# Graph attention on one core: the attention weights of all heads turned by TensorE instead of by DMA

## The chip, the cores and the metric

One core of a Trainium2 chip. The metric is the device time of one execution in microseconds (us).

## The reference

```python
h = relu(layernorm(x))                       # x: 2048 x 256
ht = (h @ W).reshape(N, 4, 256)              # W: 256 x 1024, four heads of 256
src, dst = ht . a_src, ht . a_dst            # per head and node
e = leaky_relu(src[:, :, None] + dst[:, None, :], 0.01) + adj[None]   # 4 x 2048 x 2048
att = softmax(e, axis=-1)
out = x + (att @ ht).mean(over heads)
```

All arrays are float32. `adj` is 2048 x 2048.

## The kernel before

The 2048 nodes are 16 tiles (`TILES`) of 128 rows, and a step is a pair (t, h) of tile and head, 64 in all. Every float32 operand of a matmul is split into two float16 parts, a high one (a scaled copy) and a low one (what the copy lost), and a product is three passes: high x high, high x low, low x high.

Ahead of the steps, the kernel normalises x, turns h, multiplies it by W (`h_times_w`, 12 matmuls of 512 columns to a tile, results in one of the two halves of the PSUM tensor `tp`, split by `hi_ht` on ScalarE and `lo_ht` on VectorE into `ht`), and computes src and dst. The last seven of the sixteen products overlap with the first steps of the attention.

For a step (t, h) the work is:
- `leaky` (ScalarE, Prelu) writes e[:, h, :], 128 x 2048, from `dst_rows` and a column of src. `scores` (VectorE) adds the rows of adj and takes the negated maximum of each row. `exp` (ScalarE) makes the weights and their row sums.
- The weights stand with their rows on the partitions and must be turned, to serve as the stationary operand of the sum over neighbours. This is done in one of two ways. *By rows* (`by_rows`: heads 0 to 2 of every tile, and head 3 of every third tile; 53 steps): `hi_rows` (ScalarE, for head 0 VectorE) and `lo_rows` (VectorE) write the two float16 parts into one of three slots of `rows16`, and SP's queue turns each with a DMA transpose into `wt` (`turn`). *On TensorE* (head 3 of the other tiles; 11 steps): `transpose_head` turns the float32 weights in 16 transposes of 128 x 128, eight to each half of `tp`, and `hi_head` (ScalarE) and `lo_head` (VectorE) split each half from PSUM into `wt`.
- `weighted_sum` (TensorE): 16 chunks x 3 passes = 48 matmuls of 256 columns into `f_ps`.
- `output` (VectorE) scales by the reciprocal of the row sum (`invert_sums`, once per tile) and adds to `x_out`; SP stores a tile after its fourth head.

`tp` has two halves, used in turn by "groups" (0 to 15 the products, then two for each turned head). A transpose into a half waits until `lo_of_group` says that the half was split. Every engine runs its list in the order written out by hand; SP's list mixes `turn`, `store`, `load_x` and `load_adj`. `e` holds one buffer per head, so `leaky(t, h)` waits until the weights of (t - 1, h) have been read.

Of the kernel before, what the change touches and what calls it, by code (L numbers as in the profile page):

```python
# [12 lines left out]
P = 128  # L13
# [15 lines left out]
def gat_layer(nc, x, adj, W, a, out):  # L29
# [6 lines left out]
    ROW_SLOTS = 3  # L36
# [5 lines left out]
    TURN_INC = 2 * 16  # L42
    assert HEADS == 4 and KC == 2 and D == F and N == 2048

    def by_rows(t, h):

        return h < HEADS - 1 or t % 3 == 2

    row_heads = [(t, h) for t in range(TILES) for h in range(HEADS) if by_rows(t, h)]

    def slot(t, h):
        return row_heads.index((t, h)) % ROW_SLOTS

    def turn_count(t, h):

        return row_heads.index((t, h)) // ROW_SLOTS + 1

    ctx = ExitStack()
    with ctx:
# [12 lines left out]
        rows16 = sb("rows16", [P, ROW_SLOTS, 2, N], F16)  # L72
# [22 lines left out]
        def two_heads(h):  # L95
# [9 lines left out]
        a_sb = rows16[:, 0].rearrange("p x n -> p (x n)").bitcast(F32).rearrange("p (h s d) -> p h s d", h=HEADS, s=2)  # L105
        hT16_places = [rows16[:, h].rearrange("p x n -> p (x n)").rearrange("p (b x k j) -> p b x k j", b=2, x=2, k=KC)
# [46 lines left out]
        hi_of_rows, lo_of_rows, turned = [  # L153
            [sem(f"{what}{u}") for u in range(ROW_SLOTS)] for what in ("hi_of_rows", "lo_of_rows", "turned")]
# [16 lines left out]
        def heads_before(t, h):  # L171

            return HEADS * t + h

        def weights(t, h):

            return wt[:, h]

        def group(t, half):

            return TILES + 2 * sum(not by_rows(s, HEADS - 1) for s in range(t)) + half

        def half_head(t, part, half):
            return weights(t, HEADS - 1)[:, part, HALF * half:HALF * (half + 1)].rearrange("p c i -> p (c i)")
# [9 lines left out]
        def _(sp):  # L194
# [8 lines left out]
            def store(t):  # L203
                sp.wait_ge(acc_step, HEADS * (t + 1))
                sp.dma_start(out[bass.ts(t, P), :], x_out[:, t % 2, :]).then_inc(out_written[t % 2], 16)

            def turn(t, h):
                wait(sp, sums_done, heads_before(t - 1, h) + 1)
                for part, halves in enumerate((hi_of_rows, lo_of_rows)):
                    sp.wait_ge(halves[slot(t, h)], turn_count(t, h))  # L210
                    sp.dma_start_transpose(weights(t, h)[:, part], rows16[:, slot(t, h), part]).then_inc(  # L211
                        turned[slot(t, h)], 16)
# [18 lines left out]
            for h in range(HEADS):  # L231
                sp.dma_start(dst_rows[:, h, :], dst_dram[h:h + 1, :].to_broadcast([P, N])).then_inc(dst_spread[h], 16)
            for t in range(TILES):
                if t > 0 and by_rows(t - 1, HEADS - 1):
                    turn(t - 1, HEADS - 1)
                turn(t, 0)
                if t >= 2:
                    store(t - 2)
                turn(t, 1)
                if t >= 2:  # L240
                    load_x(t)
                if t == 0:
                    sp.wait_ge(group_in_tp, TILES)
                    load_adj(1)
                turn(t, 2)
                if t + 2 < TILES:
                    load_adj(t + 2)
            if by_rows(TILES - 1, HEADS - 1):
                turn(TILES - 1, HEADS - 1)
            store(TILES - 2)  # L250
            store(TILES - 1)
# [11 lines left out]
        def _(pe):  # L263
# [54 lines left out]
            def transpose_half(t, half):  # L318
                g = group(t, half)
                pe.wait_ge(exp_done, HEADS * (t + 1))  # L320
                pe.wait_ge(lo_of_group, g - 1)
                for b in range(HALF):
                    c = HALF * half + b
                    last = pe.transpose(tp[:, g % 2, b * P:(b + 1) * P], e[:, HEADS - 1, c * P:(c + 1) * P],  # L324
                                        ident[:, :])
                last.then_inc(group_in_tp, 1)

            def transpose_head(t):
                transpose_half(t, 0)
                transpose_half(t, 1)  # L330

            def weighted_sum(t, h):
                if t == 0:
                    pe.wait_ge(src_ready, 1)
                else:
                    pe.wait_ge(acc_step, heads_before(t - 1, h) + 1)
                if by_rows(t, h):
                    pe.wait_ge(turned[slot(t, h)], TURN_INC * turn_count(t, h))
                for c in range(TILES):
                    if t == 0 and h == 0:  # L340
                        pe.wait_ge(lo_of_group, c + 1)
                    if not by_rows(t, h) and c % HALF == 0:
                        pe.wait_ge(lo_of_group, group(t, c // HALF) + 1)
                    for w_part, ht_part in ((0, 0), (0, 1), (1, 0)):
                        last = pe.matmul(f_ps[:, h, 0:D], weights(t, h)[:, w_part, c, :],  # L345
                                         ht[:, ht_part, c, h * D:(h + 1) * D],
                                         start=(c == 0 and w_part == ht_part == 0),
                                         stop=(c == TILES - 1 and w_part == 1))
# [34 lines left out]
            weighted_sum(0, 0)  # L383
            weighted_sum(0, 1)
            transpose_head(0)
            weighted_sum(0, 2)
            weighted_sum(0, 3)
            for t in range(1, TILES):
                weighted_sum(t, 0)
                if not by_rows(t, HEADS - 1):  # L390
                    transpose_head(t)
                for h in range(1, HEADS):
                    weighted_sum(t, h)

        @block.scalar
        def _(act):
# [36 lines left out]
            def leaky(t, h):  # L433
# [5 lines left out]
                elif by_rows(t - 1, h):  # L439
                    act.wait_ge(lo_of_rows[slot(t - 1, h)], turn_count(t - 1, h))  # L440
                else:
                    act.wait_ge(group_in_tp, group(t, 0))
# [11 lines left out]
            def hi_head(t):  # L454
                wait(act, sums_done, heads_before(t - 1, HEADS - 1) + 1)
                for half in range(2):
                    g = group(t, half)
                    act.wait_ge(group_in_tp, g + 1)
                    nc.scalar.activation(half_head(t, 0, half), tp[:, g % 2, :], ACT.Copy,  # L459
                                         scale=W_SCALE).then_inc(hi_of_group, 1)  # L460

            def hi_rows(t, h):
                act.wait_ge(exp_done, HEADS * t + h + 1)
                wait(act, turned[slot(t, h)], TURN_INC * (turn_count(t, h) - 1))
                if t == 0 and h == 2:
                    act.wait_ge(group_in_tp, TILES)
                nc.scalar.activation(rows16[:, slot(t, h), 0], e[:, h, :], ACT.Copy, scale=W_SCALE).then_inc(  # L467
                    hi_of_rows[slot(t, h)], 1)
# [38 lines left out]
            hi_rows(0, 0)  # L507
# [4 lines left out]
            hi_ht(13)  # L512
            hi_rows(0, 1)
            exp(0, 2)
            hi_ht(14)
            leaky(0, 3)
            hi_rows(0, 2)
            hi_ht(15)
            leaky(1, 0)
            exp(0, 3)  # L520
            for t in range(1, TILES):
                if by_rows(t - 1, HEADS - 1):
                    hi_rows(t - 1, HEADS - 1)
                leaky(t, 1)
                exp(t, 0)
                if t == 1:
                    leaky(t, 2)
                if not by_rows(t - 1, HEADS - 1):
                    hi_head(t - 1)
                if t > 1:  # L530
                    leaky(t, 2)
                exp(t, 1)
                hi_rows(t, 1)
                leaky(t, 3)
                exp(t, 2)
                hi_rows(t, 2)
                if t + 1 < TILES:
                    leaky(t + 1, 0)
                exp(t, 3)
            if by_rows(TILES - 1, HEADS - 1):  # L540
                hi_rows(TILES - 1, HEADS - 1)
            else:
                hi_head(TILES - 1)

        @block.vector
        def _(dve):
# [100 lines left out]
            def lo_head(t):  # L647
                for half in range(2):
                    g = group(t, half)
                    dve.wait_ge(hi_of_group, g + 1)  # L650
                    nc.vector.scalar_tensor_tensor(half_head(t, 1, half), tp[:, g % 2, :], W_SCALE,  # L651
                                                   half_head(t, 0, half), ALU.mult, ALU.subtract).then_inc(
                                                       lo_of_group, 1)

            def hi_rows(t, h):
                dve.wait_ge(exp_done, HEADS * t + h + 1)
                wait(dve, turned[slot(t, h)], TURN_INC * (turn_count(t, h) - 1))
                nc.vector.tensor_scalar(rows16[:, slot(t, h), 0], e[:, h, :], W_SCALE, None, ALU.mult).then_inc(  # L658
                    hi_of_rows[slot(t, h)], 1)

            def lo_rows(t, h):
                u = slot(t, h)
# [116 lines left out]
```

## Time and profile before

| | us |
|---|---|
| median of 3 runs | 445.27 |
| lowest, highest | 441.3, 447.7 |
| profiled execution | 442.51 |
| its span, first to last instruction | 440.7 |

The profile is of the one profiled execution; its times start with the span. Engines: PE is TensorE's matmuls and PEld its weight loads, DVE VectorE, ACT ScalarE, POOL GpSimd, SPq the queue of SyncE, which only issues DMAs. L12 is line 12 of the kernel.

### The profile page before, as it was taken

To read this page: it belongs to the slowest core of one execution; us is meant where nothing else is said; L and a number is where in the kernel's file an instruction comes from. 1 tells how busy PE (TensorE), PEld (TensorE's weight loads), DVE (VectorE), ACT (ScalarE), POOL (GpSimd) and SP (SyncE) were. 2 spreads that over 40 slices of the span, in tenths; PEclk is the share of its full clock that TensorE was granted. 3 is DMA by queue.
4 is the path that set the end of the run, shared out by engine and by line. 5 is a ranking of instruction groups with operands and counts; after the bars stand their busy time and mean duration, and the time that the engine had idled before them with its cause. 6 is when DMAs were issued, how large, how long until landed. Compare 5 with 4: busy or idle time off the path is not lost.

```text
span 440.7 us, 8443 instructions
## 1 busy us (share of the span) xinstructions
PE 421.0 (96%) x3584; PEld 352.9 (80%) x3584; DVE 380.7 (86%) x431; ACT 378.8 (86%) x306; POOL 0.7 (0%) x6
## 2 busy tenths in 40 slices
PE   7889988799999999999999998999998899999997
PEld 6544435699888989888989887989887788988896
DVE  3997489899999999999989899998989979999820
ACT  5466799899999999999898999898999889899610
POOL 0000000000000000000000000000000000000000
PEclk9999999899999999999999999999999999999999
DMA  8600659999999999999999999999999999999950
GB/s 266 237 0 3 271 159 156 271 169 217 180 232 205 194 231 196 248 207 219 186 227 211 234 188 233 208 225 191 216 198 240 186 217 187 241 206 194 198 103 12
DMA packets 230742, 85.53 MB, mean 194 GB/s; under 512 B 221601, under 2 KB 227745, under 8 KB 228017
## 3 DMA queue, kind: packets, MB, share of 16 engines
q1 hardware_dynamic: 230560, 84.98, 94.4%
q8 instruction: 28, 0.46, 0.4%
q14 instruction: 10, 0.07, 0.0%
q10 hardware_dynamic: 144, 0.01, 0.0%
HBM read 27.27 MB, written 2.13 MB: 67 GB/s over the span
## 4 chain that ended last, share of the span: by engine, by line
PE 80%; DMA 7%; DVE 6%; ACT 5%; SPq 1%; issue 0%
PE f_ps L345 71%; DMA wt<-rows 5%; PE tp L324 4%; PE tp L312 4%; DMA wt<-in_x_dram 2%; ACT ht L431 2%; ACT e L451 1%; ACT e L443 1%; PE f_ps L288 1%; DVE ht L616 1%; DVE stats L561 1%; SPq L211 1%; ACT rows L467 1%; DVE e L600 1%; DVE e L644 1%; DVE adj_sb L592 1%
## 5 line engine op out<-in xcount | busy, mean ns | idle before, releaser
L345 PE MATMUL f_ps<-ht,wt 128*128 128x256 f16 x3072 | 340.1, 273 | 7.8 <-DMA wt<-rows 5.5
L345 PEld LDWEIGHTS f_ps<-ht,wt 128*128 128x128 f16 x3072 | 300.9, 98 | 45.2 <-issue 4.2
L644 DVE CUSTOM_DVE_ANT_0 e<-e,adj_sb 128x2048 f32<-128x2048 f32 x64 | 146.2, 2284 | 4.6 <-ACT e L443 1.9
L664 DVE SCALAR_TENSOR_TENSOR rows<-e,rows 128x2048 f16<-128x2048 f32 x53 | 121.4, 2291 | 16.4 <-ACT rows L467 15.6
L451 ACT ACTIVATE e<-e,neg_max 128x2048 f32<-128x2048 f32 x64 | 127.5, 1992 | 1.2 <-DVE neg_max L644 1.2
L443 ACT ACTIVATE e<-dst_rows,src_col 128x2048 f32<-128x2048 f32 x64 | 127.5, 1992 | 0.6 <-DMA dst_rows<-dst_dram 0.6
L467 ACT ACTIVATE rows<-e 128x2048 f16<-128x2048 f32 x38 | 72.6, 1912 | 2.7 <-DMA wt<-rows 1.4
L312 PE MATMUL tp<-adj_sb,rows 128*128 128x512 f16 x192 | 43.3, 379 | 6.1 <-DVE ht L616 5.2
L312 PEld LDWEIGHTS tp<-adj_sb,rows 128*128 128x128 f16 x192 | 17.9, 98 | 30.0 <-DVE ht L616 8.7
L684 DVE SCALAR_TENSOR_TENSOR x_out<-f_ps,row_inv,x_out 128x256 f32<-128x256 f32 x64 | 30.6, 478 | 12.1 <-PE f_ps L345 11.8
L459 ACT ACTIVATE wt<-tp 128x1024 f16<-128x1024 f32 x22 | 21.3, 1018 | 19.7 <-PE tp L324 19.7
L651 DVE SCALAR_TENSOR_TENSOR wt<-tp,wt 128x1024 f16<-128x1024 f32 x22 | 25.9, 1217 | 6.5 <-ACT wt L459 6.5
L431 ACT ACTIVATE ht<-tp 128x1024 f16<-128x1024 f32 x16 | 16.3, 1021 | 11.7 <-PE tp L312 11.5
L616 DVE SCALAR_TENSOR_TENSOR ht<-tp,ht 128x1024 f16<-128x1024 f32 x16 | 19.5, 1221 | 7.0 <-ACT ht L431 6.9
L324 PE MATMUL tp<-ident,e 128*128 128x128 f32 x176 | 21.0, 273 | 0.0
L324 PEld LDWEIGHTS tp<-ident,e 128*128 128x128 f32 x176 | 19.6, 140 | 0.1
L658 DVE TENSOR_SCALAR rows<-e 128x2048 f16<-128x2048 f32 x15 | 18.3, 1222 | 0.0
L451 ACT ACTIVATION_READ_ACCUMULATOR e<-e,neg_max 128x1 f32 x64 | 12.1, 190 | 0.0
L561 DVE BATCH_NORM_STATS2 stats<-wt 128x6 f32<-128x256 f32 x16 | 5.7, 414 | 6.7 <-DMA wt<-in_x_dram 6.7
L356 PE MATMUL tp<-ident 128*128 128x256 f16 x66 | 9.8, 320 | 1.5 <-POOL ident L259 1.5
L356 PEld LDWEIGHTS tp<-ident 128*128 128x128 f16 x66 | 7.5, 115 | 3.3 <-POOL ident L259 1.5
L405 ACT ACTIVATE wt<-wt,shift,rstd 128x256 f32<-128x256 f32 x16 | 8.3, 588 | 0.2 <-DVE shift L579 0.2
(52 smaller groups left out, 69.1 us busy)
## 6 DMA issues: line engine op xcount, KB each, us to landing
adj_sb<-in_adj_dram SPq DMA_DIRECT2D x16, 1024.0 KB, 6.4
dst_rows<-dst_dram SPq DMA_DIRECT2D x4, 1024.0 KB, 7.9
x_out<-in_x_dram SPq DMA_DIRECT2D x16, 128.0 KB, 3.0
out_dram<-x_out SPq DMA_DIRECT2D x16, 128.0 KB, 2.7
wt<-rows SPq DMA_TRANSPOSE x106, 4.9
wt<-in_x_dram SPq DMA_DIRECT2D x3, 512.0 KB, 8.6
e<-in_L_gnn_W_dram SPq DMA_DIRECT2D x2, 512.0 KB, 5.6
rows<-in_L_gnn_a_dram SPq DMA_DIRECT2D x1, 1024.0 KB, 11.4
```

The lines of the kernel that those rows point to most:

```text
L312: last = pe.matmul(tp[:, t % 2, BANK * b:BANK * (b + 1)], hT16(batch, y)[:, k, at:at + P], w16[:, z, k, BANK * b:BANK * (b + 1)], start=(y ...
L324: last = pe.transpose(tp[:, g % 2, b * P:(b + 1) * P], e[:, HEADS - 1, c * P:(c + 1) * P], ident[:, :])
L345: last = pe.matmul(f_ps[:, h, 0:D], weights(t, h)[:, w_part, c, :], ht[:, ht_part, c, h * D:(h + 1) * D], start=(c == 0 and w_part == ht_p ...
L431: nc.scalar.activation(ht[:, 0, t, :], tp[:, t % 2, :], ACT.Copy, scale=HT_SCALE).then_inc(hi_of_group, 1)
L443: nc.scalar.activation(e[:, h, :], dst_rows[:, h, :], ACT.Prelu, bias=src_col[:, HEADS * t + h:HEADS * t + h + 1], alpha=SLOPE).then_inc(l ...
L451: nc.scalar.activation(e[:, h, :], e[:, h, :], ACT.Exp, bias=neg_max[:, h:h + 1], scale=-1.0, accum_out=row_sum[:, t % 2, h:h + 1]).then_i ...
L467: nc.scalar.activation(rows16[:, slot(t, h), 0], e[:, h, :], ACT.Copy, scale=W_SCALE).then_inc(hi_of_rows[slot(t, h)], 1)
L616: nc.vector.scalar_tensor_tensor(ht[:, 1, t, :], tp[:, t % 2, :], HT_SCALE, ht[:, 0, t, :], ALU.mult, ALU.subtract).then_inc(lo_of_group, 1)
L644: nc.vector.tensor_tensor_reduce(e[:, h, :], e[:, h, :], adj_sb[:, t % 2, :], -1.0, FLT_MAX, ALU.add, ALU.min, neg_max[:, h:h + 1]).then_i ...
L651: nc.vector.scalar_tensor_tensor(half_head(t, 1, half), tp[:, g % 2, :], W_SCALE, half_head(t, 0, half), ALU.mult, ALU.subtract).then_inc( ...
L664: nc.vector.scalar_tensor_tensor(rows16[:, u, 1], e[:, h, :], W_SCALE, rows16[:, u, 0], ALU.mult, ALU.subtract).then_inc(lo_of_rows[u], 1)
L684: nc.vector.scalar_tensor_tensor(x_out[:, u, :], f_ps[:, h, 0:D], row_inv[:, u, h:h + 1], x_out[:, u, :], ALU.mult, ALU.add).then_inc(acc_ ...
```

## The change

All 64 steps are turned on TensorE. `transpose_head`, `hi_head` and `lo_head` take any (t, h); the row copies, their slots and the DMA transposes go. TensorE turns the weights of a step one step ahead of the sums that precede it: T(0,0), T(0,1), S(0,0), T(0,2), S(0,1), and so on. ScalarE's list becomes one round per step n: `hi_head` of n, `leaky` of n + 3, `exp` of n + 2. VectorE's: `output` of n - 2, `lo_head` of n, `scores` of n + 3, with `invert_sums` ahead of the output where h is 2. SP's list has only loads and stores. The float16 room of `rows16` stays, as `room`, for the parts of the start that were kept in it.

```diff
@@ SP @@
+            sp.wait_ge(group_in_tp, TILES)
+            load_adj(1)
             for t in range(TILES):
-                if t > 0 and by_rows(t - 1, HEADS - 1):
-                    turn(t - 1, HEADS - 1)
-                turn(t, 0)
...
                 if t + 2 < TILES:
                     load_adj(t + 2)
+                store(t)
+                if t + 2 < TILES:
+                    load_x(t + 2)
@@ TensorE @@
+            def transpose_head(t, h):
+                pe.wait_ge(exp_done, HEADS * t + h + 1)
+                for half in range(2):
+                    g = group(t, h, half)
+                    pe.wait_ge(lo_of_group, g - 1)
+                    for b in range(HALF):
+                        c = HALF * half + b
+                        last = pe.transpose(tp[:, g % 2, b * P:(b + 1) * P], e[:, h, c * P:(c + 1) * P], ident[:, :])
+                    last.then_inc(group_in_tp, 1)
...
             def weighted_sum(t, h):
...
                 for c in range(TILES):
-                    if t == 0 and h == 0:
-                        pe.wait_ge(lo_of_group, c + 1)
-                    if not by_rows(t, h) and c % HALF == 0:
-                        pe.wait_ge(lo_of_group, group(t, c // HALF) + 1)
+                    if c % HALF == 0:
+                        pe.wait_ge(lo_of_group, group(t, h, c // HALF) + 1)
...
+            turns = [u for u in order if u[1] < PE_HEADS]
+            transpose_head(0, 0)
+            for t, h in order:
+                if h < PE_HEADS and turns.index((t, h)) + 1 < len(turns):
+                    transpose_head(*turns[turns.index((t, h)) + 1])
+                weighted_sum(t, h)
@@ ScalarE @@
             leaky(0, 1)
             exp(0, 0)
             hi_ht(10)
-            hi_rows(0, 0)
             hi_ht(11)
             leaky(0, 2)
             hi_ht(12)
             exp(0, 1)
...
+            for t in range(13, TILES):
+                hi_ht(t)
+            for t in range(TILES):
+                for h in range(HEADS):
+                    hi_head(t, h)
+                    if HEADS * t + h + 3 < NH:
+                        leaky((HEADS * t + h + 3) // HEADS, (h + 3) % HEADS)
+                    if HEADS * t + h + 2 < NH:
+                        exp((HEADS * t + h + 2) // HEADS, (h + 2) % HEADS)
@@ VectorE @@
+            for t in range(10, 13):
+                lo_ht(t)
             scores(0, 2)
...
+            for t in range(13, TILES):
+                lo_ht(t)
+            for t in range(TILES):
+                for h in range(HEADS):
+                    n = HEADS * t + h
+                    if h == 2:
+                        invert_sums(t)
+                    if n >= 2:
+                        output((n - 2) // HEADS, (n - 2) % HEADS)
+                    lo_head(t, h)
+                    if n + 3 < NH:
+                        scores((n + 3) // HEADS, (n + 3) % HEADS)
+            output(TILES - 1, 2)
+            output(TILES - 1, 3)
```

## Rows read from the trace of the kernel before

**Rows 1.** The page: busy time (share of the span) of TensorE, and the DMA queue.
```profile
PE 421.0 (96%) x3584; PEld 352.9 (80%) x3584; DVE 380.7 (86%) x431; ACT 378.8 (86%) x306; POOL 0.7 (0%) x6
...
q1 hardware_dynamic: 230560, 84.98, 94.4%
```

**Rows 2.** The chain of waits in order of time: start, length, what.
```profile
80.08 7.41 PE f_ps L345 x51
87.49 1.75 PE tp L324 x16
...
106.70 42.04 PE f_ps L345 x384
200.31 5.06 DMA wt<-rows
...
422.27 15.73 PE f_ps L345 x144
```

**Rows 3.** Who waited for whom: total, times, longest.
```profile
PE f_ps L345 <- DMA wt<-rows: 5.5, 5, 1.7
```

**Rows 4.** Groups of instructions by line: busy us, mean ns, idle before.
```profile
L644 DVE CUSTOM_DVE_ANT_0 e<-e,adj_sb 128x2048 f32<-128x2048 f32 x64 | 146.2, 2284 | 4.6 <-ACT e L443 1.9
L467 ACT ACTIVATE rows<-e 128x2048 f16<-128x2048 f32 x38 | 72.6, 1912 | 2.7 <-DMA wt<-rows 1.4
L459 ACT ACTIVATE wt<-tp 128x1024 f16<-128x1024 f32 x22 | 21.3, 1018 | 19.7 <-PE tp L324 19.7
L431 ACT ACTIVATE ht<-tp 128x1024 f16<-128x1024 f32 x16 | 16.3, 1021 | 11.7 <-PE tp L312 11.5
L324 PE MATMUL tp<-ident,e 128*128 128x128 f32 x176 | 21.0, 273 | 0.0
L658 DVE TENSOR_SCALAR rows<-e 128x2048 f16<-128x2048 f32 x15 | 18.3, 1222 | 0.0
...
L644 DVE DVE_READ_ACCUMULATOR2_ANT neg_max<- 128x1 f32 x64 | 5.3, 83 | 0.0
```

**Rows 5.** Windows: length, busy time (count) of each engine, PEclk, DMA share, GB/s.
```profile
82.00:84.00 2.00, 2.00 (x11) 1.44 (x10) 2.00 (x3) 0.83 (x2) 0.00 (x0) 0.50 1.21 247
...
420.00:440.00 20.00, 17.99 (x165) 16.05 (x163) 4.20 (x6) 1.94 (x2) 0.00 (x0) 1.00 0.23 50
```

**Rows 6.** The timeline around the last products: start, length, engine, what.
```profile
56.93 2.76 PE L312 MATMUL tp<-adj_sb,rows 128*128 128x512 f16 x12 [0.83 <-DVE ht L616]
...
72.66 5.08 PE L345 MATMUL f_ps<-ht,wt 128*128 128x256 f16 x45
...
76.02 1.04 ACT L431 ACTIVATE ht<-tp 128x1024 f16<-128x1024 f32 x1
...
78.80 1.22 DVE L616 SCALAR_TENSOR_TENSOR ht<-tp,ht 128x1024 f16<-128x1024 f32 x1
```

**Rows 7.** The timeline of the end.
```profile
401.01 1.99 ACT L443 ACTIVATE e<-dst_rows,src_col 128x2048 f32<-128x2048 f32 x1
...
402.90 1.99 ACT L451 ACTIVATE e<-e,neg_max 128x2048 f32<-128x2048 f32 x1
...
405.01 1.91 ACT L467 ACTIVATE rows<-e 128x2048 f16<-128x2048 f32 x1
...
420.36 1.91 PE L324 MATMUL tp<-ident,e 128*128 128x128 f32 x16
421.50 1.94 ACT L459 ACTIVATE wt<-tp 128x1024 f16<-128x1024 f32 x2 [6.73 <-PE tp L324]
...
422.55 2.36 DVE L651 SCALAR_TENSOR_TENSOR wt<-tp,wt 128x1024 f16<-128x1024 f32 x2 [5.75 <-ACT wt L459]
...
438.03 0.48 DVE L684 SCALAR_TENSOR_TENSOR x_out<-f_ps,row_inv,x_out 128x256 f32<-128x256 f32 x1 [4.76 <-PE f_ps L345]
```

**Rows 8.** The page: DMA issues, count, size each, median us to landing.
```profile
adj_sb<-in_adj_dram SPq DMA_DIRECT2D x16, 1024.0 KB, 6.4
...
wt<-rows SPq DMA_TRANSPOSE x106, 4.9
```

More of the change, by code:

```diff
@@ L35, in gat_layer @@
     HALF = TILES // 2
-    ROW_SLOTS = 3
+    PE_HEADS = 4
     NH = HEADS * TILES
@@ L41, in gat_layer, with pe_heads, place @@
     COLS = LB * P
-    TURN_INC = 2 * 16
     assert HEADS == 4 and KC == 2 and D == F and N == 2048
[L45 to L56, printed above, removed]
+    def pe_heads():
+        for t in range(TILES):
+            yield from ((t, h) for h in range(HEADS))
+    order = list(pe_heads())
+    def place(t, h):
+        return order.index((t, h))
     ctx = ExitStack()
@@ L71, in gat_layer @@
         wt = sb("wt", [P, HEADS, 2, TILES, P], F16)
-        rows16 = sb("rows16", [P, ROW_SLOTS, 2, N], F16)
+        room = sb("room", [P, 3, 2, N], F16)
         neg_max = sb("neg_max", [P, HEADS], F32)
@@ L104, in gat_layer @@
         prod = e[:, 2:4, :].rearrange("p h n -> p (h n)").rearrange("p (c d) -> p c d", d=D)
-        a_sb = rows16[:, 0].rearrange("p x n -> p (x n)").bitcast(F32).rearrange("p (h s d) -> p h s d", h=HEADS, s=2)
-        hT16_places = [rows16[:, h].rearrange("p x n -> p (x n)").rearrange("p (b x k j) -> p b x k j", b=2, x=2, k=KC)
+        a_sb = room[:, 0].rearrange("p x n -> p (x n)").bitcast(F32).rearrange("p (h s d) -> p h s d", h=HEADS, s=2)
+        hT16_places = [room[:, h].rearrange("p x n -> p (x n)").rearrange("p (b x k j) -> p b x k j", b=2, x=2, k=KC)
                        for h in (1, 2)]
@@ L152, in gat_layer @@
         lo_of_group = sem("lo_of_group")
-        hi_of_rows, lo_of_rows, turned = [
-            [sem(f"{what}{u}") for u in range(ROW_SLOTS)] for what in ("hi_of_rows", "lo_of_rows", "turned")]
         sums_done = sem("sums_done")
@@ L169, in wait, with group, half_head @@
                 eng.wait_ge(s, count)
[L171 to L184, printed above, removed]
+        def group(t, h, half):
+            return TILES + 2 * (PE_HEADS * t + h) + half
+        def half_head(t, h, part, half):
+            return wt[:, h, part, HALF * half:HALF * (half + 1)].rearrange("p c i -> p (c i)")
         def hT16(k, part):
@@ L203, in store @@
             def store(t):
-                sp.wait_ge(acc_step, HEADS * (t + 1))
+                sp.wait_ge(acc_step, place(t, HEADS - 1) + 1)
                 sp.dma_start(out[bass.ts(t, P), :], x_out[:, t % 2, :]).then_inc(out_written[t % 2], 16)
[L207 to L212, printed above, removed]
             for tiles in (slice(0, 1), slice(1, LB)):
@@ L232, in _ @@
                 sp.dma_start(dst_rows[:, h, :], dst_dram[h:h + 1, :].to_broadcast([P, N])).then_inc(dst_spread[h], 16)
+            sp.wait_ge(group_in_tp, TILES)
+            load_adj(1)
             for t in range(TILES):
-                if t > 0 and by_rows(t - 1, HEADS - 1):
-                    turn(t - 1, HEADS - 1)
-                turn(t, 0)
[L237 to L245, printed above, removed]
                 if t + 2 < TILES:
                     load_adj(t + 2)
[L248 to L251, printed above, removed]
+                store(t)
+                if t + 2 < TILES:
+                    load_x(t + 2)
             for u in range(2):
@@ L316, in h_times_w @@
                     last.then_inc(group_in_tp, 1)
[L318 to L330, printed above, removed]
+            def transpose_head(t, h):
[7 more added lines that the diff above has]
+                    last.then_inc(group_in_tp, 1)
             def weighted_sum(t, h):
@@ L335, in weighted_sum @@
                 else:
-                    pe.wait_ge(acc_step, heads_before(t - 1, h) + 1)
-                if by_rows(t, h):
-                    pe.wait_ge(turned[slot(t, h)], TURN_INC * turn_count(t, h))
+                    pe.wait_ge(acc_step, place(t - 1, h) + 1)
                 for c in range(TILES):
-                    if t == 0 and h == 0:
-                        pe.wait_ge(lo_of_group, c + 1)
-                    if not by_rows(t, h) and c % HALF == 0:
-                        pe.wait_ge(lo_of_group, group(t, c // HALF) + 1)
+                    if c % HALF == 0:
+                        pe.wait_ge(lo_of_group, group(t, h, c // HALF) + 1)
                     for w_part, ht_part in ((0, 0), (0, 1), (1, 0)):
-                        last = pe.matmul(f_ps[:, h, 0:D], weights(t, h)[:, w_part, c, :],
+                        last = pe.matmul(f_ps[:, h, 0:D], wt[:, h, w_part, c, :],
                                          ht[:, ht_part, c, h * D:(h + 1) * D],
@@ L382, in _ @@
                 h_times_w(t, whole)
[L383 to L393, printed above, removed]
+            turns = [u for u in order if u[1] < PE_HEADS]
[4 more added lines that the diff above has]
+                weighted_sum(t, h)
         @block.scalar
@@ L452, in exp, with hi_head @@
                                      accum_out=row_sum[:, t % 2, h:h + 1]).then_inc(exp_done, 1)
-            def hi_head(t):
-                wait(act, sums_done, heads_before(t - 1, HEADS - 1) + 1)
+            def hi_head(t, h):
+                if t > 0:
+                    act.wait_ge(sums_done, place(t - 1, h) + 1)
                 for half in range(2):
-                    g = group(t, half)
+                    g = group(t, h, half)
                     act.wait_ge(group_in_tp, g + 1)
-                    nc.scalar.activation(half_head(t, 0, half), tp[:, g % 2, :], ACT.Copy,
+                    nc.scalar.activation(half_head(t, h, 0, half), tp[:, g % 2, :], ACT.Copy,
                                          scale=W_SCALE).then_inc(hi_of_group, 1)
[L462 to L468, printed above, removed]
             act.dma_start(a_part[:, :], a.rearrange("h d o -> (h d o)").rearrange("(p q) -> p q", p=P)).then_inc(
@@ L511, in _ @@
             exp(0, 1)
[L512 to L543, printed above, removed]
+            for t in range(13, TILES):
[7 more added lines that the diff above has]
+                        exp((HEADS * t + h + 2) // HEADS, (h + 2) % HEADS)
         @block.vector
@@ L645, in scores, with lo_head @@
                                                ALU.min, neg_max[:, h:h + 1]).then_inc(max_done, 1)
-            def lo_head(t):
+            def lo_head(t, h):
                 for half in range(2):
-                    g = group(t, half)
+                    g = group(t, h, half)
                     dve.wait_ge(hi_of_group, g + 1)
-                    nc.vector.scalar_tensor_tensor(half_head(t, 1, half), tp[:, g % 2, :], W_SCALE,
-                                                   half_head(t, 0, half), ALU.mult, ALU.subtract).then_inc(
+                    nc.vector.scalar_tensor_tensor(half_head(t, h, 1, half), tp[:, g % 2, :], W_SCALE,
+                                                   half_head(t, h, 0, half), ALU.mult, ALU.subtract).then_inc(
                                                        lo_of_group, 1)
[L655 to L662, printed above, removed]
-                dve.wait_ge(hi_of_rows[u], turn_count(t, h))
-                nc.vector.scalar_tensor_tensor(rows16[:, u, 1], e[:, h, :], W_SCALE, rows16[:, u, 0], ALU.mult,
-                                               ALU.subtract).then_inc(lo_of_rows[u], 1)
             def invert_sums(t):
@@ L669, in invert_sums @@
                 dve.wait_ge(exp_done, HEADS * (t + 1))
-                wait(dve, acc_step, HEADS * (t - 1))
+                if t >= 2:
+                    dve.wait_ge(acc_step, place(t - 2, HEADS - 1) + 1)
                 nc.vector.tensor_scalar(row_inv[:, u, :], row_sum[:, u, :], w_scale, HEADS * SUM_SCALE,
@@ L677, in output @@
                 u = t % 2
-                dve.wait_ge(sums_done, heads_before(t, h) + 1)
+                dve.wait_ge(sums_done, place(t, h) + 1)
                 if h == 0:
@@ L682, in output @@
                 else:
-                    dve.wait_ge(acc_step, heads_before(t, h))
+                    dve.wait_ge(acc_step, place(t, h))
                 nc.vector.scalar_tensor_tensor(x_out[:, u, :], f_ps[:, h, 0:D], row_inv[:, u, h:h + 1],
@@ L716, in _ @@
             scores(0, 1)
-            lo_ht(10)
-            lo_ht(11)
-            lo_rows(0, 0)
-            lo_ht(12)
+            for t in range(10, 13):
+                lo_ht(t)
             scores(0, 2)
-            lo_ht(13)
-            lo_rows(0, 1)
-            lo_ht(14)
-            scores(0, 3)
-            lo_rows(0, 2)
-            lo_ht(15)
-            scores(1, 0)
-            invert_sums(0)
-            for t in range(1, TILES):
-                if by_rows(t - 1, HEADS - 1):
-                    lo_rows(t - 1, HEADS - 1)
-                scores(t, 1)
-                hi_rows(t, 0)
-                lo_rows(t, 0)
-                if not by_rows(t - 1, HEADS - 1):
-                    lo_head(t - 1)
-                if t > 1:
-                    output(t - 2, 3)
-                scores(t, 2)
-                lo_rows(t, 1)
-                output(t - 1, 0)
-                scores(t, 3)
-                lo_rows(t, 2)
-                output(t - 1, 1)
-                if t + 1 < TILES:
-                    scores(t + 1, 0)
-                invert_sums(t)
-                output(t - 1, 2)
-            output(TILES - 2, 3)
-            if by_rows(TILES - 1, HEADS - 1):
-                lo_rows(TILES - 1, HEADS - 1)
-            else:
-                lo_head(TILES - 1)
-            for h in range(HEADS):
-                output(TILES - 1, h)
+            for t in range(13, TILES):
+                lo_ht(t)
+            for t in range(TILES):
+                for h in range(HEADS):
[9 more added lines that the diff above has]
+            output(TILES - 1, 3)
 _INS = ['x', 'adj', 'L0_gnn_W', 'L0_gnn_a']
```

4 lines of the change are left out of this document (1 added, 3 removed).

## The prediction

> **What bounds the kernel now.** I read the page's busy table first: TensorE is busy for 421 of 440.7 us, VectorE and ScalarE for 86% each [rows 1]. A busy TensorE need not be the bound, so the chain of waits comes next, in order of time. From 80.08 us it hardly leaves TensorE: stretches of weighted sums and short stretches of 16 transposes follow each other end to end, and a DMA transpose stands in it only four times, of which the rows show the first [rows 2]. The waits of TensorE say the same: the sums waited 5 times for the transposed weights, 5.5 us in all [rows 3]. The chain gives rates free of overlap: 384 matmuls in 42.04 us and 144 in 15.73 us, both 0.109 us each, so a head of 48 matmuls is **5.24 us**; and a head turned on TensorE (16 transposes) moves the chain on by **1.75 us** [rows 2]. The timeline has 1.91 us for one such head, and the groups 21.0 us for the eleven [rows 4, 7]; the chain's figure is what the sums behind it are delayed by, since they start a little inside the last transpose. Work on TensorE from 80.08 to 438.0 us is thus nearly gapless, and anything added to it goes into the end at full price unless it fills one of the few gaps.
>
> **The change, part by part.**
> *Transposes on TensorE.* Before, 11 of the 64 heads go there (176 transposes in all, 16 to a head [rows 4]). After, all 64 do: 53 more heads, 53 x 1.75 = **92.8 us** more work on the engine that is the chain. This operation with this shape and this engine order (16 transposes between two heads of sums) is in the trace eleven times, so its price is read, not bounded.
> At this place the Trainium skill speaks against the change. The rows show the full clock, 2.4 GHz, granted through the stretch from 420 to 440 us, which holds one turned head at 420.36 and 144 sums behind it [rows 5, 7]. "TensorE: Matmul & The Clock Gate", Part 4 (PE-mode transpose), says that transposes don't count as work for the clock gate as matmuls do. By it a kernel with a turned head in every 7 us could see the clock fall, which is rival 2; with never less than three heads of sums between two turned heads, the trace can't refute it.
> *DMA transposes.* 106 issues on SP's queue go, and with them 94% of the DMA engines' time [rows 1, 8]. What they cost the chain was the waiting, 5.5 us [rows 3]; that is all they can give back. A faster sum is not among the gifts: the last 144 sums ran with a DMA share of 0.23 in their window and took 15.73 us, 0.109 us each, as in the midst of the traffic [rows 2, 5].
> *ScalarE.* Per head after: Prelu 1.89 (401.01 to 402.90), Exp with its accumulator read 2.11 (402.90 to 405.01), both with the step to the next instruction, two copies from PSUM 1.94 [rows 7]: **5.94 us**. Before, ScalarE copied 38 heads by rows at 1.9 us and 11 from PSUM; the other 15 were VectorE's [rows 4].
> *VectorE.* Scores 2.28 + 0.08, two splits from PSUM 2.36, one output 0.48 [rows 4, 7]: **5.2 us** per head, the small reciprocals (once in four heads) aside.
> *TensorE.* 5.24 + 1.75 = **6.99 us** per head. So it has the longest list by 1.05 us over ScalarE. Lists of different lengths don't yet exclude a wait in the ring, so I walked one period. Let the transposes of head n start at 0. ScalarE's first copy can start 1.14 later (420.36 to 421.50), the splits end at 424.91, that is **4.55** [rows 7]. The transposes of head n+1 start at 6.99 and need those splits (`tp` holds only two halves), and so do the sums of head n at 8.74: 2.4 us to spare. ScalarE copies till 3.08, does Prelu of n+3 till 4.97 and Exp of n+2 till 7.08, and the next copy can't start before 8.13, so it idles 1.0. The Exp is wanted by the transposes of n+2, at 13.98. VectorE scores n+3 from about 5.1 to 7.5, then outputs n-1, whose sum ended at 6.99, and its next split is due at 9.2. `invert_sums`, ahead of an output and a split in every fourth round, waits for the Exp that ScalarE ended at 0.1 of that round: VectorE reaches it later, so nothing is queued behind it. Nothing is late in this period.
> *SP's queue.* It now holds adj loads, stores and x loads only. `store(t)` holds SP until the output of (t, 3), in VectorE's round 4t + 5; the adj load queued behind it, of tile t + 3, is read in round 4t + 9, four rounds (28 us) later, and lands in 6.4 us [rows 8]. Nothing.
> *Start.* Up to the Exp of (0, 0) and the start of product 11 at 56.93 us both kernels do the same [rows 6]. Then the lists lose the row copies and splits, and `hi_ht(15)`, `lo_ht(15)` come earlier than 76.02 and 78.80 [rows 6]. Followed with 2.76 for a product of 12 matmuls, 1.02 for its copy, 1.22 for its split [rows 4, 6] and the orders of the lists: product 12 ends at 63.4, 13 at 66.1, 14 at 68.8, 15 at 72.2; the split of 14 at 71.2, that of 15 at 74.5. The first half of head (0, 0) is turned at 73.0, its second waits for `lo_ht(15)` and is done at 75.4; its splits end at 75.7 and 77.8, and each half of head (0, 1) waits for one of them, so the sums of (0, 0) start at **78.7**. That is a new wait in place of the old one: in the kernel before, the first 45 sums ran before 77.7 and the rest from 80.08 [rows 6].
> The gap before 80.08 was followed by the lower level of the clock, 1.2 GHz (0.50 from 82 to 84 us) [rows 5], and 51 sums took 7.41 us in place of 51 x 0.109 = 5.57 [rows 2]: **1.84 us**. I take the same once, as TensorE again does little but wait and turn from 72 to 78.7; bounds 0 and twice that.
> *Tail.* The last sum ends at 438.0 and the span at 440.7 [rows 7]: 2.7 us of output and store, unchanged.
>
> **Sum.** Two turned heads lie before 78.7, so 62 remain: 78.7 + 1.84 + 64 x 5.24 (335.4) + 62 x 1.75 (108.5) + 2.7 = 527.1 us of span. The profiled execution took 442.51 for a span of 440.7, so 1.8 lies around it: **529 us**. Check from the other side: 442.5 + 92.8 - 5.5 = 529.8. The profiled run lies 2.8 below the median of the three (441.3 to 447.7). I keep 529, since part of that spread may be the DMA queue that goes; a longer side of 3 us is in the range.
>
> **Rivals.**
> *1. The ring through ScalarE binds.* ScalarE has the least to spare: 1.0 us. If its copies from PSUM or the Exp grow while TensorE writes the other half of `tp` four times as often, or semaphores in the new order add up, the period becomes ScalarE's. It decides from a ScalarE round of 6.99, 17% over the rows. At 7.5 us a head: 529 + 62 x 0.5 = 560 us. Against it: the copy from PSUM takes 1.02 us for both the products and the weights [rows 4], with matmuls running.
> *2. The clock falls.* Each fall cost 1.84 us in the row above. Once per tile of four heads: 529 + 16 x 1.84 = 558; after every turned head: 647. Against it: 1.75 of 6.99 us is transposes, and no gap in TensorE's work goes with them, while the one fall seen followed 2.3 us of standing still.
> *3. The other side: no slower than before.* The busy time of TensorE is modelled. If the 0.109 us of a sum were set by something that the DMA transposes load (weight loads held up by their writes into `wt`, say), the sums would quicken when these go. To break even, 3072 sums must give back about 87 us, 0.028 us each: the point is 0.081 us. The window with little DMA shows 0.109 [rows 2, 5]. At the breakeven it would be 443 us.
> *4. The start costs more.* If the tiles of the first head, chained half by half, run at the lower clock and ScalarE trails behind by a head, 5 to 12 us more: 534 to 541.
> *5. Some transposes hide* in gaps that the chain doesn't show: at 0.95 us each, 53 x 0.8 = 42 less, 487 us. The chain moved on by 1.75 each of the ten times it stands there (the rows show one) [rows 2], which speaks against it.
>
> **How the numbers follow.** Forecast 0.77, its own range 524 to 534; rival 4 0.09; rivals 1 and 2 0.05 and 0.05; rival 3 0.01; rival 5 0.03. The range from 520 to 545 takes in the forecast, rival 4 and small forms of rivals 1 and 2, and leaves out some 0.12. Two per cent, about what a measurement of this kernel can tell from no change, is 9 us; the forecast lies 84 above. Faster 0.01, same 0.01, slower 0.98.
>
> **What would show it.** In the changed kernel's profile: transposes x1024 with near 120 ns of engine time each; a chain of about 5.24 and 1.75 us pieces with no wait longer than 1 us after 90 us; granted clock 1.00 from 90 us on; ScalarE and VectorE busy 85% and 75% of each 6.99, idling for TensorE's transposes; DMA share under 0.3. Wrong if a window of 7 us past 90 us holds less than one head, if the clock there is under 0.95, or if sums of one head take other than 5.2 to 5.3 us.

## The result and the profile after

| us | before | after |
|---|---|---|
| median (lowest, highest) | 445.39 (441.3, 447.7), 4 runs | 527.66 (526.45, 528.47), 4 runs |
| profiled execution | 442.51 | 527.36 |
| its span | 440.7 | 525.2 |

The changed kernel is slower: ratio 1.186, 95% interval 1.177 to 1.195. The forecast was 529 us, and 527.1 for the span.

The chain of waits of the changed kernel, in order of time (start, length, what):

```profile
78.87 5.24 PE f_ps L306 x48
85.86 5.24 PE f_ps L306 x48
...
300.70 1.75 PE tp L294 x16
302.45 5.24 PE f_ps L306 x48
307.69 1.75 PE tp L294 x16
309.43 5.24 PE f_ps L306 x48
...
512.04 10.49 PE f_ps L306 x96
```

These are the two pieces of [rows 2] and nothing else. A head begins every 6.99 us (302.45 to 309.43), from the first sums at 78.87 to the end at 522.5. The page's busy table and its DMA queue:

```profile
PE 512.4 (98%) x4432; PEld 446.1 (85%) x4432; DVE 375.1 (71%) x469; ACT 408.9 (78%) x374; POOL 0.7 (0%) x6
...
q1 hardware_dynamic: 10080, 29.40, 15.7%
```

Against [rows 1], TensorE has 91 us more, and the DMA engines fell from 94% to 16%. That was bought with TensorE's time, while only the 5.5 us of waits in [rows 3] had stood behind the DMA transposes. The groups that answer to [rows 4]:

```profile
L414 ACT ACTIVATE wt<-tp 128x1024 f16<-128x1024 f32 x128 | 124.1, 1020 | 78.3 <-PE tp L294 78.3
L567 DVE CUSTOM_DVE_ANT_0 e<-e,adj_sb 128x2048 f32<-128x2048 f32 x64 | 146.7, 2292 | 28.3 <-ACT e L397 28.3
L294 PE MATMUL tp<-ident,e 128*128 128x128 f32 x1024 | 122.7, 273 | 2.8 <-DVE ht L539 1.5
```

The transposes keep their price with six times as many of them: 122.7/1024 = 0.120 us of engine time each, as 21.0/176 before. ScalarE stands idle for 78.3 us in all ahead of its copies, waiting for TensorE to turn a head. One period in the timeline (start, length, engine):

```profile
300.54 1.91 PE L294 MATMUL tp<-ident,e 128*128 128x128 f32 x16
...
301.67 1.94 ACT L414 ACTIVATE wt<-tp 128x1024 f16<-128x1024 f32 x2 [1.18 <-PE tp L294]
...
302.28 5.40 PE L306 MATMUL f_ps<-ht,wt 128*128 128x256 f16 x48
302.73 2.36 DVE L574 SCALAR_TENSOR_TENSOR wt<-tp,wt 128x1024 f16<-128x1024 f32 x2 [1.48 <-ACT wt L414]
...
303.49 2.00 ACT L397 ACTIVATE e<-dst_rows,src_col 128x2048 f32<-128x2048 f32 x1
305.39 2.00 ACT L405 ACTIVATE e<-e,neg_max 128x2048 f32<-128x2048 f32 x1
...
307.52 1.91 PE L294 MATMUL tp<-ident,e 128*128 128x128 f32 x16
```

The reader can lay the period beside the one walked in the prediction: the copies start 1.13 us after the transposes, the splits end at 305.09, 4.55 us after them, and the next transposes come at 6.98. ScalarE idles 1.18 us a head.

Two windows of the changed kernel belong here too, since its granted clock did fall once, before the first product (length, busy time of each engine, granted clock, DMA share, GB/s):

```profile
12.00:14.00 2.00, 2.00 (x13) 1.63 (x12) 1.73 (x11) 1.07 (x2) 0.00 (x0) 0.54 1.03 428
14.00:16.00 2.00, 2.00 (x13) 1.49 (x12) 2.00 (x2) 2.00 (x5) 0.00 (x0) 0.60 0.98 407
```

It cost nothing on the way to product 11, which began at 56.71 us, after 56.93 in the kernel before. From 16 us to the last matmul the clock was 1.00.

### The profile page after: what moved, and what is told of

Same layout as the page of the kernel before. It is cut to its first block, busy times and chain, and to the rows that moved or that the text cites. A ratio compares the mean times of both kernels' runs of the same rounds, so it can differ in the third digit from the quotient of the medians.

```text
span 525.2 us, 10130 instructions
## 1 busy us (share of the span) xinstructions
PE 512.4 (98%) x4432; PEld 446.1 (85%) x4432; DVE 375.1 (71%) x469; ACT 408.9 (78%) x374; POOL 0.7 (0%) x6
## 4 chain that ended last, share of the span: by engine, by line
PE 92%; DVE 3%; ACT 3%; DMA 1%; SPq 0%; issue 0%
PE f_ps L306 64%; PE tp L294 21%; PE tp L281 4%; DVE ht L539 2%; DMA e<-in_L_gnn_W_dram 1%; ACT ht L387 1%; PE f_ps L257 1%; PE f_ps L248 1%; PE tp L317 1%; DVE e L523 1%; DVE e L567 0%; ACT e L405 0%; ACT wt L361 0%; ACT e L397 0%; DVE wt L574 0%; ACT e L368 0%
## 5 line engine op out<-in xcount | busy, mean ns | idle before, releaser
L306 PE MATMUL f_ps<-ht,wt 128*128 128x256 f16 x3072 | 345.6, 273 | 0.0
L574 DVE SCALAR_TENSOR_TENSOR wt<-tp,wt 128x1024 f16<-128x1024 f32 x128 | 150.9, 1220 | 83.8 <-ACT wt L414 83.8
L414 ACT ACTIVATE wt<-tp 128x1024 f16<-128x1024 f32 x128 | 124.1, 1020 | 78.3 <-PE tp L294 78.3
L294 PE MATMUL tp<-ident,e 128*128 128x128 f32 x1024 | 122.7, 273 | 2.8 <-DVE ht L539 1.5
L294 PEld LDWEIGHTS tp<-ident,e 128*128 128x128 f32 x1024 | 113.8, 140 | 4.4 <-DVE ht L539 1.7
L281 PE MATMUL tp<-adj_sb,room 128*128 128x512 f16 x192 | 43.2, 379 | 4.2 <-DVE ht L539 4.1
L281 PEld LDWEIGHTS tp<-adj_sb,room 128*128 128x128 f16 x192 | 18.1, 98 | 27.7 <-DVE ht L539 7.1
L378 ACT CAST room<-f_ps 128x1024 f16<-128x1024 f32 x4 | 4.0, 1009 | 2.5 <-PE f_ps L248 2.5
L507 DVE TENSOR_TENSOR room<-f_ps,room 128x1024 f16<-128x1024 f32 x4 | 4.9, 1222 | 1.3 <-ACT room L378 1.3
L523 DVE CUSTOM_DVE_ANT_0 e<-e,room 128x256 f32<-128x256 f32 x16 | 5.7, 421 | 0.0
```

The costliest lines, as they stand in the source:

```text
L281: last = pe.matmul(tp[:, t % 2, BANK * b:BANK * (b + 1)], hT16(batch, y)[:, k, at:at + P], w16[:, z, k, BANK * b:BANK * (b + 1)], start=(y ...
L294: last = pe.transpose(tp[:, g % 2, b * P:(b + 1) * P], e[:, h, c * P:(c + 1) * P], ident[:, :])
L306: last = pe.matmul(f_ps[:, h, 0:D], wt[:, h, w_part, c, :], ht[:, ht_part, c, h * D:(h + 1) * D], start=(c == 0 and w_part == ht_part == 0 ...
L414: nc.scalar.activation(half_head(t, h, 0, half), tp[:, g % 2, :], ACT.Copy, scale=W_SCALE).then_inc(hi_of_group, 1)
L574: nc.vector.scalar_tensor_tensor(half_head(t, h, 1, half), tp[:, g % 2, :], W_SCALE, half_head(t, h, 0, half), ALU.mult, ALU.subtract).the ...
```

## The experiments

All ran beside the kernel before, whose median was 443.2 to 444.6 us in these sets. Four are edits of the changed kernel, seven of the kernel before. Two of them, the transposes four times over and the gap, were executed once, the others four times or more.

### How long is a transpose, and does the clock last? Twice, and four times

```diff
+                    for again in range(2):      # or 4
                         for b in range(HALF):
                             c = HALF * half + b
                             last = pe.transpose(...)
```

> Each half is turned twice, the second pass over the first. My theory: all of a transpose lies on the chain, 64 x 1.75 = 112 us more, 639 us, period 8.74 us, clock at 1.00. Rival (transposes don't hold the clock up): 3.5 us of transposes in each 8.7 us period let the clock fall for some of them, at 1.84 us a fall as in the kernel before, from 660 (once in four or five heads) up to 757 (after every head).

> Each half is turned four times over: 7.0 us of transposes at a stretch, then 5.24 us of sums. My theory: 3 x 64 x 1.75 = 336 us more, 863 us, clock at 1.00 all along. Rival (transposes don't hold the clock up): after 7 us without a matmul of sums the granted clock is seen below 1.00 in windows past 100 us, and the time is at least 64 x 1.84 = 118 us longer, 980 or more.

Measured: 636.61 us (1.437 times the kernel before, 95% interval 1.434 to 1.440) for twice, 859.75 (one run) for four times, against 639 and 863 expected. The chain of the second:

```profile
306.47 5.24 PE f_ps L307 x48
311.71 6.99 PE tp L295 x64
318.69 5.24 PE f_ps L307 x48
```

and a window of it (length, busy time of each engine, granted clock, DMA share, GB/s):

```profile
300.00:400.00 100.00, 100.00 (x919) 95.65 (x918) 42.49 (x45) 47.36 (x40) 0.00 (x0) 1.00 0.08 27
```

Each sixteen transposes cost a head 1.75 us, up to 64 of them (6.99), and the clock stays at its upper level with 7.0 us of nothing but transposes in each 12.2 us. The windows show it at 1.00 from 100 us on in both runs, so the clock rival is refuted. The few us less than expected are at the start, where part of the extra passes over the first two heads falls into waits that are there anyway: the first sums began at 80.34 and 86.39 us, 2.0 and 3.0 less than 78.87 plus the price of the extra passes (3.5 and 10.5).

### What comes next after TensorE? One transpose in eight

```diff
-                    for b in range(HALF):
+                    for b in range(HALF if t == 0 else 1):
```

> From tile 1 on only one of the eight transposes of each half is made (the rest of the weights are what was left in PSUM, so the sums are of other numbers); every copy, split and wait stays. My theory: TensorE sets the 6.99 us period, ScalarE's list of 5.94 us is next. TensorE's list falls to 5.24 + 2 x 0.109 = 5.46 us, so ScalarE binds at 5.94 to 6.0 us: 60 heads x 1.04 = 62 less than 527, that is 462 to 467 us, still above the kernel before. Rival A (only TensorE's list counts, ScalarE would keep up): 60 x 1.53 = 92 less, 435. Rival B (the ring of copy and split through tp sets the period, whatever TensorE's list is): no less than 6.5 us a head, 498 or more.

Measured: 447.98 us, ratio 1.011 (1.009 to 1.013) to the kernel before. That is 14 less than I expected, and neither rival. Its timeline of ScalarE:

```profile
304.58 2.36 ACT L414 ACTIVATE wt<-tp 128x1024 f16<-128x1024 f32 x2
306.39 2.44 ACT L397 ACTIVATE e<-dst_rows,src_col 128x2048 f32<-128x2048 f32 x1
308.28 2.44 ACT L405 ACTIVATE e<-e,neg_max 128x2048 f32<-128x2048 f32 x1
310.18 0.64 ACT L405 ACTIVATION_READ_ACCUMULATOR e<-e,neg_max 128x1 f32 x1
310.27 2.37 ACT L414 ACTIVATE wt<-tp 128x1024 f16<-128x1024 f32 x2
```

No idle time stands in these lines: ScalarE binds, as expected, but at 310.27 - 304.58 = **5.69 us** a head and not 5.94. From start to start the copies take 1.81, Prelu 1.89, Exp with its read 1.99. My 2.11 for the Exp, taken from the kernel before, was the step to a row copy; where a Prelu followed it in the same trace (399.03 to 401.01) the step was 1.98. My 1.94 for the copies was their length, whose last part lies beside the next instruction. With 5.69: 527.7 less 60 x 1.30 = 449.7. So two things follow: ScalarE was 1.3 us a head from being the bound, and with seven in eight of the transposes taken away from tile 1 on the new lists are still a per cent slower than the kernel before.

### The clock at the start: a gap of 2.5 us

```diff
-                    pe.wait_ge(lo_of_group, g - 1)
+                    pe.wait_ge(lo_of_group, g if g == TILES else g - 1)
```

> The first half of head (0, 0) waits for the split of product 15 in place of that of product 14, so TensorE stands still for some 2.4 us from 71.9 us, as it did for 2.3 us in the kernel before at 77.7. My theory of the missing 1.84 us of my forecast: the clock falls after a standstill of such length, and in the changed kernel the standstills were 1.5 us at most. Then the windows from 76 to 84 us show a clock under 1.00 and the sums of (0, 0) take more than 5.4 us. Rival (the fall in the kernel before had another cause, or chance): clock 1.00 in all these windows, the time 0.5 to 1.5 us over 527.

Measured: 530.43 us (one run), span 528.3, 3.1 over the changed kernel's. Windows of this kernel:

```profile
72.00:74.00 2.00, 0.78 (x4) 0.16 (x2) 0.13 (x1) 1.02 (x1) 0.00 (x0) 1.00 0.37 49
74.00:76.00 2.00, 0.76 (x6) 0.79 (x7) 1.09 (x1) 0.00 (x0) 0.00 (x0) 0.92 0.68 270
76.00:78.00 2.00, 2.00 (x11) 2.00 (x10) 0.14 (x1) 1.02 (x1) 0.00 (x0) 0.50 0.49 205
78.00:80.00 2.00, 1.24 (x10) 0.87 (x9) 1.52 (x2) 1.49 (x2) 0.00 (x0) 0.72 0.00 0
80.00:82.00 2.00, 1.45 (x13) 1.18 (x12) 1.33 (x2) 2.00 (x2) 0.00 (x0) 1.00 0.03 8
```

and TensorE's timeline:

```profile
75.24 3.23 PE L294 MATMUL tp<-ident,e 128*128 128x128 f32 x16 [2.46 <-DVE ht L539]
...
81.78 5.40 PE L306 MATMUL f_ps<-ht,wt 128*128 128x256 f16 x48
```

The changed kernel in the same stretch:

```profile
74.00:76.00 2.00, 1.56 (x13) 1.35 (x13) 1.39 (x2) 0.56 (x1) 0.00 (x0) 1.00 0.90 369
76.00:78.00 2.00, 0.82 (x8) 0.58 (x7) 1.23 (x1) 2.00 (x2) 0.00 (x0) 1.00 0.08 33
78.00:80.00 2.00, 2.00 (x20) 1.87 (x19) 1.61 (x1) 2.00 (x2) 0.00 (x0) 1.00 0.03 8
```

The clock fell to 1.2 GHz right behind a standstill of 2.46 us; with the changed kernel's standstill of 1.50 us at this place it didn't. The expectation placed the slow instructions a little wrong: the fall caught the first transposes (16 in 3.23 us in place of 1.9), and by the sums of (0, 0) the clock was up again. The sums started 3.07 us later (81.78 after 78.71 in the timelines), which is the 3.1 of the span; that is the longer standstill and the fall together.

One execution with the gap is little by itself, but the other traces bear it out for this place. The kernel before and its seven mixes (below) all stand still for 2.34 us until the sums go on at 80.0 to 82.4 us, and in seven of these eight profiled executions the clock falls within 1.2 us of the standstill's end. In the changed kernel and the three edits of it without the gap no standstill there is longer than 1.50 us, and the clock falls there in none of the four. The length of a standstill alone doesn't decide, though. With 6 heads on TensorE the clock stayed up behind the 2.34 us. In the changed kernel the early fall (0.54 from 12 to 14 us) had no standstill over 1.03 us in the 6 us before it. One of 2.07 us, up to 23.9 us, passed without a fall in the kernel before. What else decides isn't known.

### From the other side: fewer and more heads on TensorE in the kernel before

Seven runs, each with one of these lines:

```diff
     def by_rows(t, h):
-        return h < HEADS - 1 or t % 3 == 2
+        return h < HEADS - 1                    # 16 heads on TensorE
+        return h < HEADS - 1 or t % 8 == 7      # 14
+        return h < HEADS - 1 or t % 5 == 4      # 13
+        return h < HEADS - 1 or t % 4 == 3      # 12
+        return h < HEADS - 1 or t % 2 == 1      # 8
+        return h < HEADS - 1 or t % 3 != 0      # 6
+        return True                             # 0, without transpose_head(0)
```

> The kernel before with head 3 of all 16 tiles turned on TensorE in place of 11; 48 heads by DMA. My theory (1.75 us on the chain for each head more, less what the DMA waits give back): +5 x 1.75 = 8.8, less 0 to 5.5 for the waits: 446 to 452 us, if before is 443. Rival (the cost of the change lies in the new order of the lists and not in the transposes): no change, 443 within 1.

> The kernel before with head 3 of the 8 even tiles on TensorE; 56 heads by DMA. If the DMA transposes can keep up, 3 x 1.75 = 5.2 less, 438 us. Rival (they are at their limit: 94% of the DMA engines' time is theirs): TensorE waits longer for them than it saves, 445 or more.

> The kernel before with head 3 on TensorE in tiles 0, 3, 6, 9, 12, 15 alone (6 of 64 heads; 58 by DMA). If the DMA transposes keep up, 5 x 1.75 = 8.8 less, 434 us. If they are at their limit, 58/53 of their time, so up to 9% longer from 88 us on: 450 to 475.

> The kernel before with all 64 heads turned by DMA and none on TensorE, the opposite of the change. If TensorE's list alone counted: 11 x 1.75 = 19 less, 424 us. My theory: the DMA transposes bind: 353 us of the span carried 106 of them at 94% of the engines' time over the span, so 128 need some 64/53 of that, up to 480 us; at least 450.

After these four, three between:

> Looking for a mix better than both kernels: head 3 on TensorE in 12 of the 16 tiles (all but every fourth), 52 by DMA. With 16 on TensorE no DMA wait was left at 445 us, with 11 some 8.8 us of waits made up for the five heads fewer. My theory: the first heads taken from the DMA give back more than 1.75 us each, the last ones nothing, so the best mix lies between: 440 to 443 against 444.6. Rival: the two effects cancel along the whole stretch from 11 to 16, no difference over 1 us.

> The same with 13 on TensorE (all but tiles 4, 9, 14), 51 by DMA. My theory: TensorE's list is 11 heads' list plus 3.5 us, so 440 to 442 if the DMA waits are gone already. Rival: within 1 us of the kernel before.

> The same with 14 on TensorE (all but tiles 7 and 15), 50 by DMA. My theory: no DMA waits are left, 2 x 1.75 = 3.5 us under the 445.1 of sixteen: 441.6. Rival: within 1 us of the kernel before.

| heads on TensorE | us | ratio to before (95%) | 445.08 - 1.75 x (16 - heads) | the rest |
|---|---|---|---|---|
| 16 | 445.08 | 1.001 (0.999 to 1.003) | 445.1 | 0 |
| 14 | 441.84 | 0.995 (0.993 to 0.997) | 441.6 | 0.3 |
| 13 | 439.90 | 0.992 (0.989 to 0.994) | 439.8 | 0.1 |
| 12 | 440.22 | 0.992 (0.989 to 0.995) | 438.1 | 2.1 |
| 11 (before) | 444.4 | | 436.3 | 8.1 |
| 8 | 454.73 | 1.025 (1.020 to 1.029) | 431.1 | 23.6 |
| 6 | 466.13 | 1.049 (1.045 to 1.053) | 427.6 | 38.5 |
| 0 | 491.28 | 1.106 (1.101 to 1.111) | 417.1 | 74.2 |

The fourth column is TensorE's list alone, at 1.75 us a head, counted from sixteen, where no wait for a DMA transpose is left in TensorE's waits. The last column is what remains. The waits for DMA transposes name most of it: none at 13, 0.4 us at 12, the 5.5 of [rows 3] at 11, 16.0 at 8, 27.8 at 6, 49.2 at 0. Up to 2 us of the column may be the start, where the early part of the kernel differs from run to run: the sums behind the 2.34 us began at 80.01 us in the profiled execution with 13 heads and at 82.34 in that with 12. For 8 heads, then for 0 (waiting engine and line, for whom, total, times, longest):

```profile
PE f_ps L345 <- DMA wt<-rows: 16.0, 12, 3.4
...
ACT rows L467 <- DMA wt<-rows: 8.7, 5, 2.8
```

```profile
ACT rows L466 <- DMA wt<-rows: 65.2, 31, 4.0
PE f_ps L345 <- DMA wt<-rows: 49.2, 22, 4.4
```

and the DMA queue of the kernel with 0:

```profile
q1 hardware_dynamic: 276320, 96.52, 98.5%
```

A second part of the remainder is TensorE's clock. The groups of the sums, with 16 heads and with 0:

```profile
L345 PE MATMUL f_ps<-ht,wt 128*128 128x256 f16 x3072 | 339.9, 273 | 2.3 <-DVE ht L616 2.3
```

```profile
L345 PE MATMUL f_ps<-ht,wt 128*128 128x256 f16 x3072 | 362.4, 283 | 51.9 <-DMA wt<-rows 49.2
```

The same 3072 sums kept TensorE busy for 22.5 us longer. The mean granted clock of these executions was 0.992 and 0.944 (0.981 with 8 heads, 0.978 with 6), and 5.6% of 491.2 us less 0.8% of 443.8 us is 24 us, an estimate of what the lower level took. Past 90 us it fell eleven times with 0 heads, each time within 1.6 us of the end of a standstill of 2.0 us or more; three standstills of 2.7 to 3.2 us had no fall. So the 74.2 us at 0 heads are 49.2 of waiting and some 23 of slower sums. Whether the waits would be as much longer if the clock stayed up isn't separated.

From 16 down to 13, each head taken off TensorE saves 1.73 us (445.08 to 439.90 for three) and nothing is paid for it. From 11 down the DMA transposes are at their limit, and each head moved to them costs 3.4 to 5.7 us net. The kernel before stands one or two heads on the DMA side of the bottom. With **13** heads it takes 439.9 us, 0.8% under it (interval 0.6 to 1.1%), and so it beats both kernels, by little; 12 and 13 aren't told apart.

Of the expectations for the mixes, those for 14, 12 and 6 heads held, 13 came a tenth under its range, and 8 went as its rival said. Two missed. For 0 heads the mechanism was named and the time was 11 too low. For 16 heads I expected 446 to 452 us with the kernel before at 443; it came at 445.08 beside 444.6, no change that can be told. So the five heads gave back some 8 us and not 5.5 at most. A time without change is also what the rival forecast there, that the cost lies in the new order of the lists; it is refuted by the line from 16 to 13 heads in the old order. Carried on to 64 heads that line gives 445.08 + 48 x 1.75 = 529.1, and the changed kernel, in the new order, takes 527.66.

## Why the prediction was right, and which terms it missed

**TensorE is the chain, and a transpose goes in at full price.** Shown. 53 x 1.75 = 92.8 was the main term. The periods of the changed kernel are 5.24 + 1.75; doubling and quadrupling the transposes adds 1.75 a head again for each sixteen; and in the other direction the mixes of 13 to 16 heads lie on the same line.

**Start.** The first sums were put at 78.7 and came at 78.87, through the chain that was walked: split of product 15, transposes, copy, split, transposes. The steps on the way came up to 0.3 us earlier than walked; the split of product 15 ended at 74.26 against 74.5.

**One fall of the clock, 1.84 us: this term missed.** It was copied from the kernel before, on the argument that TensorE "does little but wait and turn". From 72 us on the clock stayed up; that is nearly all of the 1.9 us between 527.1 and 525.2 of span. The run with the gap shows what I had overlooked: at this place the fall came with a standstill of 2.46 us, and in the changed kernel the transposes had broken the standstill into pieces of 1.50 and 1.18 us. The bounds held the measured value, 0. The fall that the changed kernel did have, from 12 to 16 us, wasn't foreseen; that it cost nothing is luck.

**What the DMA transposes give back.** 5.5 us [rows 3] was called all that can come back, and the changed kernel has none of these waits. The check sum, with the fall of the clock taken out that the kernel before has and the changed one lacks, is 442.5 + 92.8 - 5.5 - 1.84 = 528.0, against 527.4 of the profiled execution. The step from 11 to 16 heads gave back some 8 us by the medians, so 5.5 as the most that can come back was too low; how much of the rest is waits and how much the start isn't separated.

**ScalarE is next, 1.05 us away.** The order is shown, the size was off: its list is 5.69 us, 1.30 away. The 5.94 added the full length of the copies and, for the Exp, a step to another neighbour, where steps from start to start of a back-to-back stretch were wanted. In the forecast this stood off the path and cost nothing; in the expectation of the one-in-eight run it cost 14 us.

**The rivals.** ScalarE's ring didn't bind (no wait of TensorE past 90 us); the clock fell neither per head nor per tile (1.00 in every window from 60 us on). That the sums would quicken without DMA traffic is refuted by 5.24 us a head at a DMA share of 0.16 over the whole span. No transpose hid.
At the place where the Trainium skill was weighed ("TensorE: Matmul & The Clock Gate", Part 4, PE-mode transpose: transposes don't count for the clock gate as matmuls do), the measurement decides against it here: 1.00 granted through stretches of 7.0 us of float32 transposes. In the run with the gap the clock even rose again at some time from 78 to 80 us, when TensorE had done nothing but transposes since 75.24.

What stays open: why TensorE's waits for DMA transposes grow from 0.4 to 5.5 us with the step from 12 heads to 11, and not before, and what besides a standstill decides whether the clock falls. The patterns with 13, 12 and 11 heads differ in where the tiles with four DMA heads lie as well as in their number, and that wasn't separated. How far below 440 us another placing of the same number of heads would come wasn't tried.

## What to carry to other kernels

A transfer queue that is 94% busy costs little as long as only some 5 us of waiting stand behind it on the engine that sets the end: price an exchange by what the bound engine gets and gives, here 1.75 us for each head against some 5 to 8 us back in all. Where a resource is near its limit, look with a few mixes for the point where the waits begin, and not for an all-or-nothing answer on either side (64 heads 528 us, 0 heads 491, 13 heads 440). Take an engine's list from start-to-start steps in a stretch where it never waits, since lengths overlap and a step to another neighbour can be longer.

## What the runs showed of the hardware

- Float32 transposes of 128 x 128 (granted clock 1.00) move TensorE on by 0.109 us each, 1.75 for 16 and 6.99 for 64; the last one's recorded end reaches some 0.16 us into the matmuls behind.
- Where the clock fell to 1.2 GHz, 16 of them took 3.23 us in place of 1.91.
- The granted clock stayed at 1.00 with 7.0 us of transposes in each 12.2 us, from 100 to 800 us.
- With 0 heads on TensorE, 22 waits for DMA transposes (49.2 us) went with a mean granted clock of 0.944, and the sums took 362.4 us in place of 339.9 (16 heads, 0.992). A wait could cost twice, once as itself and once by a lower clock behind it.
- With DMA transposes at their limit, the queue moved some 200 GB/s while its packets filled 98.5% of the engines' time (0 heads on TensorE).
- ScalarE's instructions read 2.4 us long in the one-in-eight run and 2.0 in the changed kernel, for the same work and the same 1.89 us from start to start of Prelu. In the run in which the engine never idled the recorded length was greater and the step was not.
